# Normalisation a token tile at a time on four engines, with lent staging and staggered query/key matmuls

## What was changed

A round of normalisation now covers a token tile (four pieces), not a pair. VectorE takes the moments of pieces 0 and 1, ScalarE those of 2 and 3; GpSimd squares the means and normalises pieces 0 and 1, ScalarE 2 and 3. VectorE transposes a tile one round behind. The places of XN that belong to tiles 12 to 15 serve as eight more staging places for x until shortly before those tiles need them. The layout of XN goes by token tile. The query/key matmuls of a tile are split in quarters that run in four successive steps, the h matmuls likewise, and the ring gives up the query/key weights quarter by quarter. The constant of the joining matmul is loaded from ScalarE's queue, the query/key loads wait for the first four pieces, and most masks move to later tiles. In the first chunk the last four weights are multiplied tile by tile.

```diff
-NSLOT = 5
+NSTG = 5
+NLENT = 8
...
-    return 0 if ti < 4 else 2 if ti < 8 else 1
+    return 0 if ti < 4 else 2 if 8 <= ti < 12 else 1
...
+def applied(s):
+    ti, k = divmod(s, 4)
+    return ("g_app", 2 * ti + k + 1) if k < 2 else ("a_app", 2 * ti + k - 1)
+def lent_tile(slot):
+    return NT - 1 - (slot - NSTG) // 2
+def staging_plan():
+    slot_of, use_of, wait_for = {}, {}, {}
+    last = [(-1 - i, None) for i in range(NSTG + NLENT)][::-1]
+    uses = [0] * (NSTG + NLENT)
+    count = 0
     def put(piece, sem, value):
+        nonlocal count
+        open_to = [b for b in range(NSTG + NLENT)
+                   if b < NSTG or piece[0] == "x" and piece[1] < 4 * lent_tile(b) - 4]
+        b = min(open_to, key=lambda i: last[i][0])
+        uses[b] += 1
+        slot_of[piece], use_of[piece], wait_for[piece] = b, uses[b], last[b][1]
+        last[b] = (count, (sem, value))
+        count += 1
...
-                if ti == 0:
-                    sync.dma_start(qm_sb.ap(), qm_d).then_inc(S["c_ld"], 16)
+                if ti == 3:
                     sync.dma_start(bd_sb.ap(), bd_d).then_inc(S["c_ld"], 16)
...
+            for s in range(4):
+                g.wait_ge(S["st%d" % SLOT["x", s]], 16 * USE["x", s])
             for i in range(8):
-                g.dma_start(WR.ap()[:, i * 2560:(i + 1) * 2560], qkh_d[i])\
+                g.dma_start(WR.ap()[:, i * 2048:(i + 1) * 2048], wqk_d[i])\
                     .then_inc(S["qw%d" % i], 16)
+            for i in range(2):
+                g.dma_start(WR.ap()[:, (8 + i) * 2048:(9 + i) * 2048], wh_d[i])\
+                    .then_inc(S["hw%d" % i], 16)
...
+            def squares(r):
+                g.wait_ge(S["v_bn"], 2 * r + 2)
+                mean, var = pairs2(stt(r))[:, 0, 0:2], pairs2(stt(r))[:, 1, 0:2]
+                g.tensor_tensor(m2p, mean, mean, op=ALU.mult).then_inc(S["g_m2"], 1)
+                g.wait_ge(S["g_m2"], r + 1)
+                g.tensor_tensor(var, var, m2p, op=ALU.add).then_inc(S["g_e2"], 1)
+            def normalise(r):
+                for k in range(2):
+                    s = 4 * r + k
+                    if k == 0:
+                        g.wait_ge(S["v_rs"], r + 1)
+                    if s >= 4:
+                        g.wait_ge(S["v_x"], s - 3)
+                    g.tensor_scalar(xb(s).bitcast(BF16), stage(("x", s)), rstd_t(r)[:, k:k + 1],
+                                    nmr_t(r)[:, k:k + 1], op0=ALU.mult, op1=ALU.add)\
+                        .then_inc(S["g_app"], 1)
...
+            for r in range(NT):
+                squares(r)
+                normalise(r)
...
+            a.dma_start(qm_sb.ap(), qm_d).then_inc(S["c_qm"], 16)
+            def own_stats(r):
+                if r >= 2:
+                    a.wait_ge(S["p_m"], r - 1)
+                for k in (2, 3):
+                    s = 4 * r + k
+                    n = 4 * r + 2 * (k - 2)
+                    a.wait_ge(S["st%d" % SLOT["x", s]], 16 * USE["x", s])
+                    if n:
+                        a.wait_ge(S["a_st"], n)
+                    a.activation(junk, stage(("x", s)), AF.Identity, bias=0.0,
+                                 scale=1.0 / 1024.0, accum_out=stt(r)[:, 2 * k:2 * k + 1])\
+                        .then_inc(S["a_st"], 1)
+                    a.wait_ge(S["a_st"], n + 1)
+                    a.activation(junk, stage(("x", s)), AF.Square, bias=0.0,
+                                 scale=1.0 / 32.0, accum_out=stt(r)[:, 2 * k + 1:2 * k + 2])\
+                        .then_inc(S["a_st"], 1)
+            def normalise(r):
+                a.wait_ge(S["v_rs"], r + 1)
+                for k in (2, 3):
+                    s = 4 * r + k
                     if s >= 4:
                         a.wait_ge(S["v_x"], s - 3)
...
+            for r in range(NT):
+                own_stats(r)
+                a.wait_ge(S["p_m"], r + 1)
+                a.activation(m2s, pairs2(st_ps(r))[:, 0, :], AF.Square).then_inc(S["a_m2"], 1)
+                a.wait_ge(S["v_var"], r + 1)
+                a.activation(sd_t, var_t, AF.Sqrt, bias=0.0, scale=1.0).then_inc(S["a_sq"], 1)
+                if r >= 4:
+                    scores_q(r - 4)
+                if r in (8, 12):
+                    h_out(r // 4 - 2)
+                normalise(r)
+            scores_q(12)
+            h_out(2)
+            for ti in range(13, NT):
+                scores_q(ti)
+            h_out(3)
...
+            def factors(r):
+                v.wait_ge(S["a_m2"], r + 1)
+                v.scalar_tensor_tensor(var_t, pairs2(st_ps(r))[:, 1, :], EPS, m2s,
+                                       op0=ALU.add, op1=ALU.subtract).then_inc(S["v_var"], 1)
+                v.wait_ge(S["a_sq"], r + 1)
+                v.reciprocal(rstd_t(r), sd_t).then_inc(S["v_rc"], 1)
+                v.wait_ge(S["v_rc"], r + 1)
+                v.scalar_tensor_tensor(nmr_t(r), pairs2(st_ps(r))[:, 0, :], -1.0, rstd_t(r),
+                                       op0=ALU.mult, op1=ALU.mult).then_inc(S["v_rs"], 1)
...
             def turn(r):
+                for k in range(4):
+                    s = 4 * r + k
+                    v.wait_ge(S[applied(s)[0]], applied(s)[1])
+                    v.transpose(xn_words[:, r, :, k * 32:(k + 1) * 32],
...
+                if u < NJ:
+                    v.wait_ge(S["p_last"], u // 4 + 1)
+                elif u < RING:
+                    v.wait_ge(S["p_h"], 4)
+                else:
...
+            for r in range(NT):
                 moments(r)
                 if r >= 1:
                     turn(r - 1)
+                if r >= 5:
+                    scores(r - 5)
+                for _ in range(masks_of(r)):
+                    mask_sum(0, m)
+                    m += 1
+                factors(r)
+            turn(NT - 1)
+            scores(11)
+            scores(12)
             blocks_on(0)
             mix(0, 0)
+            scores(13)
             mix(0, 1)
+            scores(14)
+            mix(0, 2)
+            scores(15)
...
+                t.wait_ge(S["a_st"], 4 * r + 4)
                 if r >= 2:
                     t.wait_ge(S["v_rs"], r - 1)
+                t.wait_ge(S["g_e2"], r + 1)
+                t.matmul(st_ps(r), qm_sb.ap(), stt(r), start=True, stop=True)\
+                    .then_inc(S["p_m"], 1)
             def gen(ti, part):
                 if part == 0:
                     t.wait_ge(S["v_x"], 4 * ti + 4)
+                    if ti >= 5:
+                        t.wait_ge(S["v_post"], ti - 4)
+                for j in range(4 * part, 4 * part + 4):
+                    if ti == 0 and j % 2 == 0:
+                        t.wait_ge(S["qw%d" % (j // 2)], 16)
+                    for two in range(2):
+                        mm = t.matmul(bank(ti % 5), xn[:, ti, j, two, :], wc[:, j, two, :],
+                                      start=(j == 0 and two == 0), stop=(j == 15 and two == 1))
+                if ti == NT - 1:
+                    mm.then_inc(S["p_last"], 1)
+                elif part == 3:
                     mm.then_inc(S["p_gen"], 1)
+            def gen_h(gi, part):
+                if part == 0:
+                    if gi == 0:
+                        t.wait_ge(S["hw0"], 16)
+                        t.wait_ge(S["hw1"], 16)
+                    else:
+                        t.wait_ge(S["a_h"], gi)
+                for q in range(8 * part, 8 * part + 8):
+                    mm = t.matmul(bank(5).rearrange("p (t k) -> p t k", t=4), wh[:, q, :],
+                                  xn[:, 4 * gi:4 * gi + 4, q // 2, q % 2, :],
                                   start=(q == 0), stop=(q == 31))
+                if part == 3:
+                    mm.then_inc(S["p_h"], 1)
...
-            t.wait_ge(S["c_ld"], 48)
-            for r in range(3):
-                join_stats(r)
-            gen(0, 0)
-            join_stats(3)
-            gen(0, 1)
-            join_stats(4)
-            gen(1, 0)
-            gen(1, 1)
-            gen(0, 2)
-            gen(1, 2)
-            join_stats(5)
-            gen(0, 3)
-            gen(1, 3)
-            join_stats(6)
-            for part in range(4):
-                gen(2, part)
-            for part in range(4, 8):
-                for ti in range(3):
-                    gen(ti, part)
-                if part < 7:
-                    join_stats(part + 3)
-            for ti in range(3, NT):
-                for r in ((2 * ti + 4, 2 * ti + 5)):
-                    if r < NPAIR:
-                        join_stats(r)
-                    for part in (range(0, 2) if r % 2 == 0 else range(2, 8)):
-                        gen(ti, part)
-                if ti == NT - 1:
+            t.wait_ge(S["c_qm"], 16)
+            join_stats(0)
+            for step in range(NT + 4):
+                for part in (1, 2, 3):
+                    if 0 <= step - part < NT:
+                        gen(step - part, part)
+                if step == NT:
```

(189 more changed lines are left out.)

26 lines of the change are left out of this document (2 added, 24 removed).

## The computation

```python
def reference(data, mask, weight, bias, W, b, Wq, Wk, A, Bm):   # data: (8, 2048, 4096)
    xn = layernorm(data)                                        # over the 4096 features
    bm = mask.reshape(128, 32, 128, 32).sum(axis=(1, 3)) > 0    # 32x32 blocks
    wb = weight with the blocks where bm is False set to 0
    attn = einsum('bsk,nk->bsn', xn, wb) + bias
    q = einsum('bsi,ni->bsn', xn, Wq).reshape(B, S, 8, 32)      # Wk for k in the same way
    w = softmax(einsum('bsed,bsed->bse', q, k) / sqrt(32))      # over 8 experts
    h = einsum('bsi,eri->bser', xn, A)                          # rank 16
    ffn = einsum('bsi,oi->bso', xn, W) + b + einsum('bse,bser,eor->bso', w, h, Bm)
    return data + attn + ffn
```

## Baseline

| what | value |
|---|---|
| time, median of 3 runs | 1327.66 us (1321.92 to 1508.93) |
| profiled execution, its time | 1318.13 us |
| profiled execution, its span | 1316.6 us |
| PE busy in 200 to 300 us | 64.72 us, granted clock 0.81 |
| PE busy in 460 to 660 us | 194.97 us, granted clock 0.98 |
| PE busy in 660 to 1000 us | 339.40 us, granted clock 1.00 |
| 86 query/key matmuls from 327.43 us on | 20.45 us |
| first mixing of a weight | 355.46 us |
| first weight matmul | 358.16 us |
| queue of x, masks and weights | 235.04 MB (x 33.55, first masks 8.39), 55.0% of the span on 16 engines |
| queue of the query/key/h weights | 10.49 MB, 5.1% of the span on 16 engines |

### Profiler output for the unedited kernel

How to read it: one execution, slowest core, us unless ns; L and a number is a source line. 1 busy time by engine, 2 the same in 40 slices (tenths; PEclk the granted TensorE clock), 3 DMA queues, 4 the chain that set the end, 5 groups by cost and what they waited for, 6 DMA issues and landing times.

```text
span 1316.6 us, 15307 instructions; the slowest of 8 cores (1300.6 to 1316.6 us)
## 1 busy us (share of the span) xinstructions
PE 1121.7 (85%) x5016; PEld 506.5 (38%) x5016; DVE 713.7 (54%) x863; ACT 135.7 (10%) x247; POOL 200.4 (15%) x164
## 2 busy tenths in 40 slices
PE   0274667566988389999999999999999999999998
PEld 0132323222333134444444444444444444444443
DVE  0445454454365567656756765665676566477111
ACT  0453343444100000000000000000000000000000
POOL 1000000000001211221122122222221221221212
PEclk9986868877999789999999999999999999999999
DMA  8743443443398879988997998999799889979223
GB/s 160 189 150 128 160 129 127 160 158 113 88 275 288 246 262 323 328 259 295 330 302 269 315 327 255 306 332 297 258 322 325 271 290 333 317 250 334 82 73 104
DMA packets 105983, 313.63 MB, mean 238 GB/s; under 512 B 12080, under 2 KB 13232, under 8 KB 105904
## 3 DMA queue, kind: packets, MB, share of 16 engines
q1 hardware_dynamic: 64944, 235.04, 55.0%
q10 hardware_dynamic: 36864, 67.13, 14.7%
q0 software_dynamic: 4096, 10.49, 5.1%
HBM read 285.34 MB, written 33.55 MB: 242 GB/s over the span
## 4 chain that ended last, share of the span: by engine, by line
PE 59%; DMA 21%; issue 8%; DVE 7%; ACT 3%; POOL 1%; DVEq 0%; ACTq 0%; SPq 0%; POOLq 0%
PE PS L588 51%; DMA STG<-wf 7%; DMA STG<-xs 5%; DMA R<-xr 4%; PE PS L549 4%; DMA idb_sb<-idb 2%; DVE WR L444 2%; PE PS L559 2%; PE PS L598 2%; ACT R L342 2%; DVE MS L414 1%; DMA R<-biasA 1%; DVE STG L434 1%; DMA STG<-mask 1%; POOL R L277 1%
## 5 line engine op out<-in xcount | busy, mean ns | idle before, releaser
L588 PE MATMUL PS<-WR,XN 128*128 128x512 bf16 x4096 | 912.0, 380 | 13.8 <-DVE WR L444 11.4
L588 PEld LDWEIGHTS PS<-WR,XN 128*128 128x128 bf16 x4096 | 400.6, 98 | 503.1 <-issue 28.2
L277 POOL TENSOR_TENSOR R<-R 128x512 f32<-128x512 f32 x128 | 182.1, 1426 | 686.3 <-DMA R<-xr 686.2
L451 DVE TENSOR_TENSOR R<-PS,R 128x512 f32<-128x512 f32 x128 | 87.9, 688 | 285.3 <-PE PS L598 168.2
L444 DVE TENSOR_TENSOR WR<-STG 128x1024 bf16<-128x1024 f32 x128 | 179.7, 1404 | 82.5 <-DMA STG<-wf 71.0
L434 DVE TENSOR_TENSOR STG<-STG,BME 128x1024 f32<-128x1024 f32 x128 | 165.8, 1295 | 25.9 <-DMA STG<-wa 19.0
L414 DVE TENSOR_REDUCE MS<-STG 128x16 bf16<-128x1024 int32 x128 | 149.5, 1211 | 9.8 <-DMA STG<-mask 9.6
L549 PE MATMUL PS<-WR,XN 128*128 128x512 bf16 x512 | 151.9, 465 | 0.0
L535 PE MATMUL PS<-SMALL,qm_sb 128*128 128x4 f32 x64 | 14.6, 299 | 154.3 <-ACT SMALL L317 117.6
L549 PEld LDWEIGHTS PS<-WR,XN 128*128 128x128 bf16 x512 | 60.2, 122 | 79.5 <-issue 46.0
L342 ACT ACTIVATE R<-STG,SMALL 128x1024 bf16<-128x1024 f32 x64 | 75.9, 1233 | 45.6 <-DVE SMALL L472 45.6
(11 more groups left out here) (36 smaller groups left out, 162.7 us busy)
## 6 DMA issues: line engine op xcount, KB each, us to landing
STG<-mask SPq DMA_DIRECT2D x128, 512.0 KB, 7.5
STG<-wa SPq DMA_DIRECT2D x128, 512.0 KB, 7.5
STG<-wf SPq DMA_DIRECT2D x128, 512.0 KB, 6.1
STG<-xs SPq DMA_DIRECT2D x64, 512.0 KB, 4.8
R<-xr ACTq DMA_DIRECT2D x128, 256.0 KB, 7.5
out<-R ACTq DMA_DIRECT2D x128, 256.0 KB, 6.6
WR<-qkh POOLq DMA_DIRECT2D x8, 640.0 KB, 27.1
R<-biasA POOLq DMA_DIRECT2D x8, 256.0 KB, 8.7
```

The source lines that it names most:

```text
L277: g.tensor_tensor(xres(j), xres(j), bias_c(c), op=ALU.add)\
L451: v.tensor_tensor(xres(j), bank(j % 7), xres(j), op=ALU.add)\
L588: return t.matmul(bank(j % 7), xn[:, u % NJ, two, ti * 128:(ti + 1) * 128], wc[:, u % RING, two, :], start=(u % NJ == 0 and two == 0), sto ...
```

## Expected

The normalisation stage, in rounds of 12 us, was taken to bound the gain: last factors 98 us earlier plus some 10 us in the tail, 1328 - 108 = 1220 us, range 1187 to 1262 us.

## Timing with the edit

Run time went down by 10.3%.

| | before | after |
|---|---|---|
| median | 1324.79 us (1321.51 to 1508.93, 4 runs) | 1203.3 us (1185.36 to 1381.92, 4 runs) |
| profiled execution, its span | 1316.6 us | 1183.1 us |
| span of the core read here | 1316.6 us | 1183.3 us |
| last factors (end of the last normalisation chain) | 328.64 us | 202.11 us |
| first weight matmul | 358.16 us | 231.57 us |

The ratio of the two is 0.8973, 95% interval 0.8912 to 0.9034: 0.1027 x 1324.8 = 136 us less. In the column of after two of the four times (1214.31 and 1381.92 us) and in that of before one (1508.93 us) are from a slower, disturbed state of the chip, which the ratio leaves out, so that 0.8973 x 1324.8 = 1189 us says more of the kernel after than its median.

What follows compares the result with a forecast made beforehand.

Steps and rivals of the forecast that it cites:

- A tile took 18.5 us, 5.4 us of it a wait for x: Normalisation stage before: 18.5 us a token tile, about 5.4 us waiting for x, the rest two rounds in series over four engines.
- ScalarE's loop takes 10 us: Each round after: four statistics passes and two normalisations, 7.5 us, plus about 2.6 us from join to factors.
- 9.5 us a step: TensorE in each step of the normalisation stage after: 40 matmuls at the 0.238 us pace.
- VectorE adds its own condition: Each round after: transpositions wait for GpSimd's normalisations, up to 2.8 us each, ending 8 us after factors; 11.5 us in all.
- Sixteen rounds of 12 us, 20 us of start, 15 us of waits: last factors at 227 us: Whole normalisation stage after: 192 us of rounds plus start and waits; last factors at 227 us, 98 us earlier.
- The transfers of the stage need 196 us of all queues: Loads of the normalisation stage: 196 us of all queues, barely allowing the forecast.
- The tail gains 10 us, as weight mixing starts by quarters: After the normalisation stage: some 10 us gained because weight mixing starts by quarters.
- GpSimd could take 6 us a piece and undo it all: Rival in GpSimd's normalisation: about 6 us a piece, rounds 17 to 18 us, about 1320 us; within 2% had chance 0.05.
- the 325 us of before: End of the normalisation stage before: the time the prediction took for the last factors, 325 us.

## Looking back

### Why the prediction was right, and where its terms were off

The main cause: the normalisation stage got shorter from the inside. The last factors came 126.5 us earlier, of 133.3 us by which the spans differ; the weight matmuls behind them are the same. Of the 126.5 us, 107.2 us are fifteen token tiles at 11.8 us each in place of 18.9 us. The other 19.3 us are the start: the first tile's factors came at 25.3 us in place of 44.6 us, since TensorE's first join no longer waits until 36.4 us for a constant behind the loads of x. The trace shows that wait gone; no run changed it alone.

The shorter tiles take both parts of the change, the whole-tile rounds and the lent staging places. With one lent place in place of eight the kernel took 1260.31 us, ratio 0.9455, 72 us under before, and a tile 16.7 us. With the lent places put into the old pair rounds it took 1291.58 us, ratio 0.9705, 39 us under, and a tile 16.6 us. Over fifteen tiles that is 32.8 us and 35.1 us, together 68 us, where both at once give 107.2 us. In the times both at once give 136 us, 25 us more than the sum, where each of the three differences has an interval of about 8 us either way. Each part alone leaves a wait that the other removes: a load of 7.12 us inside each round, or joins behind blocks of matmuls.

- **A tile took 18.5 us, 5.4 us of it a wait for x.** That is right for the tile that was read, but it is not the price of the wait over the stage: there ScalarE waited 39.3 us for x and VectorE 28.6 us, so between 2.5 and 4.2 us a tile, by the one or by both. And the rest, about 13 us, does not stand by itself. With the places alone the waits for x fell from 67.9 to 13.9 us, but a tile got only 2.3 us shorter, and the last factors came 33 us earlier. TensorE's joins then sat in program order behind blocks of 24 and 32 matmuls, 14.3 us in one case. (The old rounds ran on three engines, not four: GpSimd was idle in them.)
- **ScalarE's loop takes 10 us.** Right: 9.4 us measured in five rounds in a row. With all four normalisations on ScalarE these rounds grew to 11.7 us and the kernel to 1221.53 us, ratio 0.915. So this loop, not the transfers, sets a round where x is at hand. Two other engines are close behind: TensorE, for which the prediction allowed 9.5 us a step, was busy 46.00 us of 48 us and idle for only 0.29 to 0.57 us before a join, and VectorE was busy 41.64 us. So a shorter loop of ScalarE would gain at most some 0.3 us in most of these rounds before TensorE stops it, by an estimate from this idle time; it was not tried.
- **VectorE adds its own condition, since GpSimd's normalisation takes up to 2.8 us a piece, 11.5 us a round.** The mis-sized term: it took 1.20 us, less than ScalarE's 1.23 us. The transpositions ended 5.3 us after the factors (138.47 to 143.81 us), not 8 us, and TensorE waited for none of them in these rounds. The estimate scaled an addition of two inputs to an operation of one. The Trainium skill's "GPSIMD Engine Reference", section "4.1 Engine selection", says that GpSimd is about half as fast as VectorE for operations of two inputs and roughly at line rate for one. The trace agrees: GpSimd took 1.43 us for 512 elements of two inputs, VectorE 0.69 us for as many with one of the two in PSUM, and GpSimd 1.20 us for 1024 elements of one input.
- **Sixteen rounds of 12 us, 20 us of start, 15 us of waits: last factors at 227 us.** They came at 202.1 us. First factors were there at 25.3 us where 20 + 12 = 32 us were allowed; fifteen rounds of 9.4 us make 141 us, not 180 us; the rest, 202.1 - 25.3 - 141 = 35.8 us, is waiting, not 15 us. One error hid about half of the other, and that is luck: with rounds of 9.4 us and all else as predicted, the sum would be 1220 - 16 x 2.6 = 1178 us, below the stated range of 1187 to 1262 us. The waiting lies at both ends, 18.9 us in the five rounds up to 91.2 us and 16.6 us in the five from 138.5 us on. At the start ScalarE waited 15.9 us for x; one piece took 34.36 us to land while the query/key weights were loading. But the last of these rounds, 11.7 us, waited for TensorE, whose 39 matmuls ahead of the join took 11.6 us at a granted clock of 0.77. At the end, when the lent places are given back one by one, rounds take 11.4 to 16.5 us: ScalarE waited 11.3 us for x, VectorE 6.7 us for x and 8.7 us for masks.
- **The transfers of the stage need 196 us of all queues.** Too large, and not the limit: up to 202 us the engines were busy 0.81 of the time, 164 us, and only 0.60 in the last 63 us. They can have been the limit at the start only, with a share of 1.00 from 24 to 91 us; no run shows it.
- **The tail gains 10 us, as weight mixing starts by quarters.** It was 6.7 us on the cores read, 5.3 us on average over the eight; mixing began 13 us before the first weight matmul, before it was 2.7 us. That the one made the other was not tried alone.
- **GpSimd could take 6 us a piece and undo it all.** It took 1.20 us.

The predicted 1220 us is 17 us over the median, and 31 us over 0.8973 x 1324.8 = 1189 us, which is 2 us inside the lower end of the range. Of the 31 us, 25 us lie in the last factors: the rounds were put 39 us too long and the start 7 us, the waiting 21 us too short. The rest is in the base: the 325 us of before were the last join, its last factors came at 328.6 us, and the median is 1324.8 us, not 1328 us.

The chain of the kernel after shows the long landing of x at the start, which no experiment took away:

```profile
37.95 34.36 DMA XN<-xs
72.45 1.16 ACT WH L335 x2
```

### What to carry to other kernels

A stage of short steps in series over several engines is sized by one round: add the steps of the engine that closes the loop, then see how close the other engines come (here two of them to within about 0.3 us in some rounds), then ask for each input how early it can be loaded. Fewer rounds and more staging are worth more together than apart: without places the transfer lies in the round, without fewer rounds part of the freed time goes into a wait for the next engine in order. And when a pipeline is fed from space that must be given back, its last rounds are dearer: here 11.4 to 16.5 us where the full space gave 9.4 us and hardly any of it 16.7 us.

### What the runs showed of the hardware

- One-input normalisation on GpSimd (1024 elements, float32 to bfloat16, two scalars per partition) takes 1.20 us, ScalarE's 1.23 us; they ran side by side.
- While the query/key and h weights came through GpSimd's queue, with a cast from float32 to bfloat16, all queues together moved fewer bytes at the same busy share than when these loads had landed: 217 GB/s at 0.99 from 37 to 68 us, 339 GB/s at 1.01 from 68 to 91 us (216 to 221 and 324 to 340 GB/s over the eight cores). A 512 KB piece of x asked for at 37.95 us landed 34.36 us later, where the median of such pieces was 9.4 us. The five pieces of x asked for from 26.91 us on, just ahead of it, took 26.3 to 39.2 us, so part of this may be the order of x's own queue; no run separates the two. The Trainium skill's "DMA: Bandwidth & Descriptors", section "Rules for kernel authors", says that loads from SP, ACT and GpSimd run on the same 16 engines and interleave. The trace agrees in so far as x on SyncE's queue took these 34.36 us while the query/key weights came on GpSimd's and the engines' share was 0.99.
- TensorE's granted clock was 0.77 of 2.4 GHz while it was busy 36.67 of 67 us, and 1.00 while it was busy 46.00 of 48 us. In the kernel without the quarters the stretch from 24 to 96 us, with TensorE busy for 43.04 of 72 us, had 0.98 on the core read and 0.79 to 0.99 over the eight cores. Eight query/key matmuls took 3.28 us at 33.33 us, after an idle start, 0.41 us each, though the granted clock from 33 to 37 us reads 1.00; 31 took 7.07 us in the middle, 0.23 us each. What slowed the eight is not shown.
- The stagger by quarters was worth nothing measurable: 1196.88 us without it, ratio 0.8989 against 0.8973, though the third join came 17 us later.
